# The last block's gate and up products from whole numbers, group by group, with the scales put on as PSUM is read

**Profile.** How to read it: one execution, slowest core, us unless ns; L and a number is a source line. 1 busy time by engine, 2 the same in 40 slices (tenths; PEclk the granted TensorE clock), 3 DMA queues, 4 the chain that set the end, 5 groups by cost and what they waited for, 6 DMA issues and landing times. The chain is left out here.

```text
span 1407.5 us, 32864 instructions
## 1 busy us (share of the span) xinstructions
PE 1330.7 (95%) x11934; PEld 978.2 (69%) x11934; DVE 1030.7 (73%) x2328; ACT 795.1 (56%) x1753; POOL 766.2 (54%) x963
## 2 busy tenths in 40 slices
PE   5788999989999999999999899999999999999998
PEld 2445866677678777868686667667777768586775
DVE  6988887876778889877777787968696778665121
ACT  3877787877687868877885244333424432331221
POOL 3656688688787577887544435254434434351221
PEclk8879999999999999999999999999999999999999
DMA  7573578578985554787662100641001000000000
GB/s 207 160 177 83 124 136 165 134 136 154 166 162 131 119 127 113 146 179 140 137 129 48 46 1 16 256 135 38 8 9 38 16 1 34 20 9 16 1 16 16
DMA packets 232356, 131.95 MB, mean 94 GB/s; under 512 B 151738, under 2 KB 215458, under 8 KB 231298
## 3 DMA queue, kind: packets, MB, share of 16 engines
q1 hardware_dynamic: 230956, 129.77, 39.9%
q10 hardware_dynamic: 1238, 0.07, 0.1%
HBM read 75.00 MB, written 19.92 MB: 67 GB/s over the span
## 5 line engine op out<-in xcount | busy, mean ns | idle before, releaser
L2004 PE MATMUL ps<-x3h,w1gu 128*128 128x256 f16 x1792 | 298.9, 273 | 3.4 <-DVE prod L1657 3.4
L1255 ACT ACTIVATE Pe<-ps,nmax 128x256 f32<-128x256 f32 (+3 forms) x512 | 252.8, 535 | 62.2 <-DVE nmax L1398 36.2
L1398 DVE TENSOR_REDUCE nmax<-ps 128x1 f32<-128x384 f32 (+3 forms) x352 | 222.7, 635 | 42.3 <-PE ps L1894 37.9
L2004 PE MATMUL ps<-x3l,w1gu 128*128 128x256 f16 x896 | 244.2, 273 | 0.0
L2004 PEld LDWEIGHTS ps<-x3h,w1gu 128*128 128x128 f16 x1792 | 175.3, 98 | 28.1 <-DVE prod L1657 5.0
L1393 DVE TENSOR_TENSOR pt<-ps,pt 128x512 f16<-128x512 f32 (+1 forms) x256 | 161.3, 632 | 34.8 <-ACT pt L1239 33.8
L1135 POOL TENSOR_TENSOR int1l<-prod,int1h 128x256 f16<-128x256 f32 x112 | 95.5, 858 | 137.1 <-ACT int1h L1354 137.1
L1239 ACT ACTIVATE pt<-ps 128x512 f16<-128x512 f32 (+1 forms) x256 | 143.3, 560 | 39.4 <-PE ps L1901 30.4
L1891 PE MATMUL ps<-kT,qT 128*128 128x256 f16 (+3 forms) x512 | 138.2, 305 | 16.0 <-ACT Pe L1255 15.0
L1901 PE MATMUL ps<-identf,Pe 128*128 128x128 f32 x928 | 148.0, 279 | 2.9 <-DVE pt L1393 2.0
L838 POOL TENSOR_TENSOR stp<-Pe,stp 128x512 f16<-128x512 f32 (+1 forms) x96 | 103.9, 1082 | 40.6 <-ACT stp L1247 40.5
(11 more groups left out here) (269 smaller groups left out, 3377.6 us busy)
## 6 DMA issues: line engine op xcount, KB each, us to landing
w1gu<-w_gu SPq DMA_DIRECT2D x7, 1024.0 KB, 8.1
x_dram<-xr SPq DMA_DIRECT2D x18, 256.0 KB, 3.1
xr<-in_x SPq DMA_DIRECT2D x16, 256.0 KB, 3.5
x2a<-x_dram SPq DMA_DIRECT2D x4, 1024.0 KB, 5.7
vq<-in_q1g SPq DMA_DIRECT2D x28, 128.0 KB, 2.5
vz<-in_z1g SPq DMA_DIRECT2D x28, 128.0 KB, 3.9
vs<-in_s1g SPq DMA_DIRECT2D x28, 128.0 KB, 4.6
w_gu<-vh SPq DMA_DIRECT2D x56, 64.0 KB, 2.3
```

Source lines behind the costliest of these rows:

```text
L1255: ins = act.activation(Pe[:, u % 2, x * w:(x + 1) * w], ps[:, u % 2, x * w:(x + 1) * w], ACT.Exp, bias=nmax[:, u % 4, x:x + 1])
L1398: dve.tensor_reduce(nmax[:, u % 4, 0:g], ps[:, u % 2, 0:g * w].rearrange("p (g w) -> p g w", g=g), AX, ALU.max, negate=True).then_inc(sem( ...
L2004: ins = pe.matmul(ps[:, bank, piece * H2:piece * H2 + H2], w1gu[:, j // 2, 2 * piece + pw, k, cols], px[:, k, h * H2:h * H2 + H2], start=( ...
```

**Timings so far.**

- median of 3 runs: 1409.56 us (1409.43 to 1413.32)
- profiled execution: 1409.34 us, of which the span of the trace is 1407.5 us
- mean granted TensorE clock: 0.981
- busy share of the span: PE 95%, PEld 69%, DVE 73%, ACT 56%, POOL 54%

**Task.**

```python
x = L0_attn_hidden_states                                  # [4, 512, 512]
x = _layernorm(x + _L0_attn_ref(x, Wq, Wk, Wv, Wo))        # 32 heads of 16, 8 key heads, causal
x = _layernorm(x + _L0_ffn_ref(x, ...))                    # 4-bit packed weights, 512 -> 1376 -> 512
x = _layernorm(x + _L1_attn_ref(x, ...))                   # down to 128, two Hydra passes, up to 512
x = _layernorm(x + _L1_ffn_ref(x, ...))                    # the part that changes

def _L1_ffn_ref(x, gate_w, gate_z, gate_s, ...):           # H = 512, I = 1792, groups of 128 rows
    W = (w - z) * s          # w, z whole numbers 0..15; z and s one per group of 128 rows and column
    gate = silu(x @ W_gate)  # [2048, 512] @ [512, 1792]: four groups along the 512
    up = x @ W_up
    return (gate * up) @ W_down
```

**Patch.** For the last block alone (f = 3, `LAST`) gate and up are made otherwise. The chunks' whole numbers times 256 (`vi`, exact in fp16) are now also stored to DRAM, and after block 2's use SP loads them over the high parts in `w1gu` (`w1_whole`). A step `f1_gq` (m, x) makes two groups of gate (x = 0, 1) or up (x = 2, 3) side by side in one bank, each as two matmuls: whole numbers times x high and times x low. The bank is then read by ScalarE with the group's scale (`q_a`), by VectorE with the other group's scale and the sum (`q_d`), and GpSimd adds the two pairs (`q_s`). Silu and the gate-up product read SBUF then. These steps use five banks (1, 3, 4, 2, 0). The scales are loaded once, with one column per output tile, by two DMAs that ScalarE issues (`scol`). The first half's intermediate of block 3 gets a place of its own (`int1_alt`). The diff also gives tiles 3, 6 and 7 of `LO_POOL` to VectorE, holds `weights_a` (Hydra's weights) back until all chunks are stored (its place in SBUF overlaps `vi`), merges some semaphores, and changes the tables `WO_AT`, `CH0_AT`, `IN_AT` and `FFN0_AT`, and with them the order of steps on all engines.

```diff
-LO_POOL = (3, 6, 7, 12, 13, 14, 15)
+LO_POOL = (12, 13, 14, 15)
...
+LAST = NI - 1
+Q_BANKS = (1, 3, 4, 2, 0)
+NQB = len(Q_BANKS)
+
+
+def q_key(q):
+
+    return gate1(LAST, 0, 0) + q // 4, q % 4
+
+
+def q_no(m, x):
+
+    return 4 * (m - gate1(LAST, 0, 0)) + x
...
-            A("POOL", "w1_q", c, 1950, [("w1c", c)], r)
+            A("POOL", "w1_q", c, 1950, [("w1c", c), ("w1s", c - 2) if c >= 2 else None], r)
             A("ACT", "w1_hi", c, 420, [("w1_q", c), ("w1s", c - 1) if c else None], r)
             A("POOL", "w1_lo", c, 720, [("w1_hi", c)], r)
-            A("SP", "w1s", c, 600, [("w1_lo", c)], r)
+            A("SP", "w1s", c, 900 if CH1[c][0] in "gu" else 600, [("w1_lo", c)], r)
...
+            A("SP", "weights_a", 0, 5500, [("x2a", 0), ("w1s", NC1 - 1)], R0)
...
+            A("ACT", "scol", 0, 200, [("x3ld", 1)], fill)
+        if f == LAST:
+            for n in range(W1N):
+                A("SP", "w1_whole", n, 4200, [("f1_gu", (f - 1, 1, 2 * n + 1), 1)], fill)
...
+                for x in range(4 if f == LAST else 0):
+                    q = q_no(m, x)
+                    A("PE", "f1_gq", (m, x), 445, [("x3l", (f, 2 * h + 1)), ("w1_whole", j // 2), ("q_d", q_key(q - NQB)) if q >= NQB else ("x3l", (f, 3 if q == 4 else 2)) if q >= 3 else None], mm - 1)
+                    A("ACT", "q_a", (m, x), 400, [("f1_gq", (m, x)), ("f1_prod", m - 2) if m - 2 >= gate1(LAST, 0, 0) else ("x3l", (f, 1))], soon)
+                    A("DVE", "q_d", (m, x), 440, [("q_a", (m, x))], soon)
+                    if x % 2:
+                        A("POOL", "q_s", (m, x // 2), 850, [("q_d", (m, x)), ("q_d", (m, x - 1))], soon)
...
-WO_AT = 0
-CH0_AT = [-10 + 0.5 * c for c in range(NC0)]
+WO_AT = 4
+CH0_AT = [-14 + 0.6 * c for c in range(NC0)]
 CH1_AT = [CH0_AT[-1] + 6 + 4 * c for c in range(NC1)]
-IN_AT = [-20, -10] + [FIRST[t] - 24 for t in range(2, NT)]
-FFN0_AT = [(37, 162), (226, 520), (402, 467), (482, 717), (721, 889), (877, 907), (899, 904), (912, 982)]
+IN_AT = [-20, -10, -6, 74, 67, 72, 64, 111, 83, 112, 173, 37, 134, 274, 270, 293]
+FFN0_AT = [(681, 847), (918, 1183), (748, 803), (709, 731), (727, 1078), (1078, 1118), (1174, 1294), (1256, 1265)]
...
+        vi = lq("vi", [P, 2, W1C], F16)
...
+        scol = cb("scol", [P, 2, KD, F1.n])
...
+        q_out = [t[:, :, :].rearrange("p l c -> p (l c)")[:, 0:4 * H2].rearrange("p (x n) -> p x n", x=4) for t in (yc, xc)]
+        int1_alt = [[t[:, :, :].rearrange("p l c -> p (l c)").bitcast(F16).rearrange("p (j n) -> p j n", n=H2) for t in pair] for pair in ((zg, yy), (ty, yp))]
+
+        def int1_at(part, half, j):
+
+            if half == 2 * LAST:
+                return int1_alt[part][j // 8][:, j % 8, :]
+            return int1[part][:, j, :]
...
+            cols = slice(c0, c0 + n)
+            if k == "d":
+                for part, v in ((0, vh), (1, vl)):
+                    sp.dma_start(w1d_dram[part][g, :, cols], v).then_inc(sem("st_w1"), 16)
+            else:
+                m = "gu".index(k)
+                sp.dma_start(w1gu_dram[c0 // W1C, :, 2 * m:2 * m + 2, g, :], vhl[:, :, :]).then_inc(sem("st_w1"), 16)
+                sp.dma_start(w1q_dram[c0 // W1C, :, m, g, :], vi[:, c % 2, :]).then_inc(sem("st_w1"), 16)
...
+                sp.wait_ge(sem("st_w1"), 32 * NC1)
...
+                if kind == "w1_whole":
+                    if key == 0:
+                        sp.wait_ge(sem("st_w1"), 32 * NC1)
+                    sp.wait_ge(sem("f1_gu"), gate1(LAST - 1, 1, 2 * key + 1) + 1)
+                    sp.dma_start(w1gu[:, key, 0:4:2, :, :], w1q_dram[key]).then_inc(sem(f"ld_w{key}"), 16)
...
-            own.link(pool.tensor_scalar(q, q.bitcast(I32), W_SCALE, 0.0, ALU.mult, ALU.add))
-            pool.tensor_tensor(q, q, vs[:, c % NVQ, :], ALU.mult).then_inc(sem("w1_q"), 1)
+            whole = vi[:, c % 2, :]
+            if 2 <= c < 2 * KD * W1N + 2:
+                pool.wait_ge(sem("st_w1"), 32 * (c - 1))
+            own.link(pool.tensor_scalar(whole, q.bitcast(I32), W_SCALE, 0.0, ALU.mult, ALU.add))
+            pool.tensor_tensor(q, whole, vs[:, c % NVQ, :], ALU.mult).then_inc(sem("w1_q"), 1)
...
+                if kind == "q_s":
+                    m, o = key
+                    q = q_no(m, 2 * o + 1)
+                    pool.wait_ge(sem("q_d"), q + 1)
+                    to = q_out[m % 2]
+                    pool.tensor_tensor(to[:, 2 * o, :], to[:, 2 * o, :], to[:, 2 * o + 1, :], ALU.add).then_inc(sem("q_s"), 1)
...
+                if kind == "scol":
+                    act.wait_ge(sem("ld_x3_1"), 16)
+                    for n, k in enumerate("gu"):
+                        act.dma_start(scol[:, n, :, :], A[f"s1{k}"].rearrange("g (j p) -> p g j", p=P), allow_slow_non_contiguous=True).then_inc(sem("ld_tab_s1"), 16)
+                if kind == "q_a":
+                    m, x = key
+                    q, g = q_no(m, x), 2 * (x % 2)
+                    act.wait_ge(sem("f1_gu"), gate1(LAST, 0, 0) + q + 1)
+                    if q == 0:
+                        act.wait_ge(sem("ld_tab_s1"), 80)
+                    if q >= 8:
+                        act.wait_ge(sem("f1_prod"), m - 1)
+                    act.activation(q_out[m % 2][:, x, :], ps[:, Q_BANKS[q % NQB], 0:H2], ACT.Copy,
+                                   scale=scol[:, x // 2, g, m % NJ1:m % NJ1 + 1]).then_inc(sem("q_a"), 1)
...
+                    if key < gate1(LAST, 0, 0):
+                        act.wait_ge(sem("f1_gu"), key + 1)
+                        gate = ps[:, F1_GATE_BANK[key], 0:H2]
+                    else:
+                        act.wait_ge(sem("q_s"), 2 * (key - gate1(LAST, 0, 0)) + 1)
+                        gate = q_out[key % 2][:, 0, :]
+                    act.activation(sg1[:, key % 2, :], gate, ACT.Silu, scale=1.0 / W_SCALE).then_inc(sem("f1_sg"), 1)
...
+                    if half == 2 * LAST + 1:
+                        act.wait_ge(sem("f1_down"), 2 * half - 2)
+                    elif 0 < half < 2 * LAST:
                         act.wait_ge(sem("f1_down"), 2 * half)
...
+            if kind == "q_d":
+                m, x = key
+                q, g = q_no(m, x), 2 * (x % 2) + 1
+                to = q_out[m % 2][:, x, :]
+                dve.wait_ge(sem("q_a"), q + 1)
+                dve.scalar_tensor_tensor(out=to, in0=ps[:, Q_BANKS[q % NQB], H2:S], scalar=scol[:, x // 2, g, m % NJ1:m % NJ1 + 1], in1=to,
+                                         op0=ALU.mult, op1=ALU.add).then_inc(sem("q_d"), 1)
+                return
...
+                if key < gate1(LAST, 0, 0):
+                    up = ps[:, F1_GATE_BANK[key], H2:S]
+                else:
+                    dve.wait_ge(sem("q_s"), 2 * (key - gate1(LAST, 0, 0)) + 2)
+                    up = q_out[key % 2][:, 2, :]
+                dve.scalar_tensor_tensor(out=prod1[:, key % 2, :], in0=up, scalar=1.0 / W_SCALE, in1=sg1[:, key % 2, :],
...
+                    if f < LAST:
+                        pe.wait_ge(sem("f1_lo"), gate1(f, h, NJ1) - 4)
...
+                if piece >= NJ1 - 4 or f == LAST:
...
+        def pe_groups(pe, m, x):
+            q, h, j = q_no(m, x), m // NJ1 % 2, m % NJ1
+            if x == 0 and j == 0:
+                pe.wait_ge(sem("x3l"), NB * LAST + 2 * h + 2)
+            if 3 <= q < NQB:
+                pe.wait_ge(sem("x3l"), NB * LAST + (3 if q == 3 else 4))
+            if q >= NQB:
+                pe.wait_ge(sem("q_d"), q - NQB + 1)
+            if h == 0 and j % 2 == 0 and x == 0:
+                pe.wait_ge(sem(f"ld_w{j // 2}"), w1_landed(j // 2) + 16)
+            cols = slice(j % 2 * P, j % 2 * P + P)
+            for n in range(2):
+                g = 2 * (x % 2) + n
+                for part, px in enumerate((x3h, x3l)):
+                    ins = pe.matmul(ps[:, Q_BANKS[q % NQB], n * H2:n * H2 + H2], w1gu[:, j // 2, x // 2 * 2, g, cols],
+                                    px[:, g, h * H2:h * H2 + H2], start=(part == 0), stop=(part == 1))
+            ins.then_inc(sem("f1_gu"), 1)
```

More of the change, by code:

```diff
@@ L506, in ffn1 @@
                 e = None
-                for piece in range(2):
+                for x in range(4 if f == LAST else 0):
[5 more added lines that the diff above has]
+                        A("POOL", "q_s", (m, x // 2), 850, [("q_d", (m, x)), ("q_d", (m, x - 1))], soon)
+                for piece in range(0 if f == LAST else 2):
                     old = ("f1_down", 4 * f + 2 * h - 1, 0) if j >= 2 and (f or h) else None
@@ L510, in ffn1 @@
                           takes=1 if piece == 0 else 0)
+                if f == LAST:
+                    e = ("q_s", (m, 0))
                 A("ACT", "f1_sg", m, 390, [e, ("f1_prod", m - 2) if m >= 2 else None], soon)
-                A("DVE", "f1_prod", m, 430, [("f1_sg", m)] + ([("f1_hi", m - 2), ("f1_lo", m - 2)] if m >= 2 else []), soon, frees=("f1_gu", (f, h, j)))
-                down = ("f1_down", 4 * f + 2 * h - 1, DOWN1_PIECES - 1)
```

(21 more changed lines are left out.)

50 lines of the change are left out of this document (21 added, 29 removed).

**Forecast.** The prediction took TensorE's work and its gaps to bound the kernel: 1409.3 - 24.5 (matmuls) + 2 (waits) + 4 (scales' load) - 4 (order) = 1386.8, that is 1387 us, range 1371 to 1401.

**After the run.** New time over old: 0.9884, so faster.

The changed kernel takes 1394.0 us (1393.2 to 1396.0), the kernel before 1410.0 us in the same runs: ratio 0.9884, 95% interval 0.9866 to 0.9901. That is 16 us faster; forecast were 1387 us, range 1371 to 1401. The profiled execution took 1393.23 us, its span 1391.4 (before 1409.34 and 1407.5).

The account below looks back on a forecast made before the run.

Parts of the forecast that it names:

- The matmuls taken out: Last block's gate and up: 224 fewer matmuls, all on TensorE's path, saving 24.5 us.
- +2 for waits: Last block: small TensorE waits where a product's bank isn't free yet, 2 us; upper bound 29 us.
- The scales' load, +4: FFN block 0 and Hydra: `scol` DMAs may hold ScalarE and stall TensorE, 4 us; bounds 0 and 34.9 us.
- The chunks: GpSimd's new store wait, larger stores, later `weights_a` and `w1_whole` are covered: cost 0 for all three.
- The new order, -4: Changed tables, all engines: work kept back as filling gains 4 us, a third of TensorE's 10.9 us gap at 747 to 897.
- (a): ScalarE stands behind both DMAs of the scales' load: 27 us in place of 4, 1410 at worst; chance 0.14.
- (b): The order wins more, closing half the early idle time and the gap at 747: 17 us, 1374; chance 0.13.
- (c): GpSimd becomes the bound of the last block at 2.8 us a tile: 10 us, 1395; chance 0.07.
- (d): VectorE becomes the bound of attention in tiles 3, 6 and 7: 45 us more work, up to 1432; chance 0.08.
- (e): The clock falls in the last block: about 1430 if at the low level half of the time; chance 0.03.
- (f): The change doesn't save, only if the removed products weren't on the path; no size or chance given.
- The named signs: Last block: 104 us after last `x3l`, `q_d` waits under 5; wrong if `x3l` moves over 10 or stretch shrinks under 15.

Follow-up runs that it names:

- run 7: Changed kernel with its last block made as before (672 gate and up matmuls), chunk changes, scales' load and new tables kept: 1416.1 us, ratio 1.0034.
- Run 6: Changed kernel without GpSimd's pair sum `q_s`; Silu and product read the first pair alone: 1396.0 us, ratio 0.9902.
- Runs 3 and 4: Changed kernel with the scales' load in 56-byte pieces (3: 1394.3 us, 0.9886) or issued by SP instead of ScalarE (4: 1393.7 us, 0.9882).
- run 8: Kernel before with whole numbers kept and stored, GpSimd's new wait, later `weights_a` and scales' load; last block and tables as before: 1443.4 us, 1.0256.
- run 10: Kernel before with the real waits, larger stores and scales' load, but the three planner lines, last block and tables as before: 1445.2 us, 1.0255.
- run 9: Kernel before with three planner lines of the change alone (two waits, a store's assumed length), no instruction changed: 1433.5 us, ratio 1.0171.
- run 5: Changed kernel with `LO_POOL` alone as before (tiles 3, 6 and 7 by GpSimd again), lists planned anew: 1399.8 us, ratio 0.9925.

**Why the prediction was right in its number, and where its steps were not.**

The time lies in the range and 7 us above the forecast. Its largest term held; two others were wrong by 23 and 33 us, with opposite signs. That the sum came out near is luck: the prediction knew of neither.

- **The matmuls taken out, -24.5 with +2 for waits: right in the mechanism, the waits too small.** Between run 7 and the changed kernel lie 22.1 us, forecast 22.5. By the stretches 18.2 of them lie from the last `x3l` on; the rest is attention, which ended 5.5 us later in run 7's profile by the same lists, so that the nearness of 22.1 to 22.5 is partly chance. The stretch itself shrank by 18.5, not 22.5, against the kernel before. 12 of the 448 matmuls were done before the last `x3l`, so 436 x 0.1092 + 222 x 0.2158 = 95.5 us of products stood in 107.5, against 120.0 in 126.0 before: 12.0 us of waits and way out in place of 6.0, so the +2 should have been +6. The helpers were sized too short: `q_a` takes 0.474 us and not 0.38, `q_d` 0.477 and not 0.42. Whether that is the price of a scale read for each output column, which the earlier trace rows don't have, wasn't tried. Run 6 shows that 2.6 of the 6 us stood behind GpSimd; that the longer `q_a` and `q_d` make the rest is likely and not shown.
- **The scales' load, +4: the hold came, by another path, and its price isn't found in the whole.** The second DMA held ScalarE 4.39 us, by the pattern of the earlier trace rows. The prediction let TensorE work on for 7.9 us from banks 5 to 7; it stood 2.3 us after the hold began, for 3.5 us, because Hydra's product was next in its list and waited for ScalarE's step. The bound of 17.4 us for a DMA was too high: its packets took 26.4% of 16 engines' 30 us, 8.8 ns each, not 38.9. Both had landed 10.9 us after the first issue; the estimate of 22 us from the Trainium skill (VectorE: DVE Perf Modes, The three transpose paths) is twice that, so the trace doesn't agree with it for this load, which isn't the transpose that the page times. Runs 3 and 4 win 3.5 us in the stretch and nothing in the whole.
- **The chunks, "Cost 0 for all three": this step failed.** The argument was that ScalarE's `w1_hi` waited for the same store anyway. It did, but on another engine and later: GpSimd stood one chunk ahead of it. Under the old tables the part costs 33 us (run 8), 36 if it isn't planned for (run 10). In run 8 GpSimd waits only 13.9 us for the store, and there most of the loss is the order that the planner deals: the same lists without the real part are run 9, 24 us. `weights_a` used up its cover: it goes out at 728.2 in place of 699.1, and Hydra's first product with these weights (`wdT`) starts at 742.2 in place of 710.9; the product after attention's end that opens its chain (`in`) starts 2.7 us later, 2.1 of which are attention's own.
- **The new order, -4: this step failed too.** The tables are worth 27.3 us on this program (1421.3 - 1394.0), of it 6 by `LO_POOL`, and -20 us on the kernel before. The prediction asked what they win on the kernel before, by filling the gap after attention; that gap grew. What they did is make up for most of what the chunk part costs. Together with the scales' load the two cost 6.1 us (run 7 less before by medians; its ratio gives 2 to 8 us), where 0 was forecast. These 6.1, the 0.4 us that the last block gave less, and the 0.7 by which the kernel before's median in these runs lies above 1409.3 are the 7.2 us missed.
- **The rivals.** (a) fell by runs 3 and 4. (b), an order that wins 17 us and gives 1374, didn't come: the tables win more than that on this program, but from what the change itself had cost, not from the gaps of the kernel before. (c): GpSimd's three steps took 2 x 760 + 669 ns, 2.2 us for a tile, and it was busy 62.6 us of 107.5 (58 said): no bound, though 2.6 us stood behind it (run 6). (d) fell by run 5; the low parts cost VectorE 35 us, not 45. (e): the granted clock from 1283.9 to the last matmul was 1.00, so the rule of the Trainium skill (TensorE: Matmul & The Clock Gate, A second HAM failure mode: psum-queue depth-cycling) shows no effect in this loop over five banks. (f) fell: the stretch shrank by 18.5 us.
- **The named signs.** From the last `x3l` to the end 107.5 (104 said); the last `x3l` moved by 2.4 us, under the 10 named; the stretch shrank by 18.5, over the 15 named. TensorE's waits for `q_d` were to sum to under 5 us: they are 1.6 us on the matmuls and 12 on the weight loads, and what they cost by the count above is about 6, so this sign was missed. By the two signs that were to prove it wrong the prediction passed, and neither could see the two steps that failed: a sign for the chunk part (GpSimd's waits for the store, or the last chunk's time) was missing.

**What to carry over.**

In a program whose order is laid out by a planner from assumed durations, a wait on one engine is not free because another engine waits for the same thing: look in the lists where the waiting instruction stands. Cost a structural part and the tables retuned with it as one term, because neither has a price of its own; here the edit cost 33 us and the tables won 27 after it, while the tables first cost 20 and the edit after them won 13.5. Before a difference of 10 to 30 us in such a kernel is put down to an edit, change one number of the plan that means nothing.

**What the runs showed that was not expected.**

The same lists (but for the place of `scol` in run 4) ended attention at 748.7, 752.6, 754.2, 754.7 and 757.1 us in five profiled executions (the changed kernel and runs 6, 7, 4 and 3), and the whole time spread much less (1393.2 to 1396.7 for the four with the new last block). So a difference under about 8 us in attention's end in one profile is no evidence here without the median beside it, while the last stretch, 107.5 to 107.6 us in the four profiles named at run 6, can be read to a fraction of a microsecond.
